# Last stage of a fused two-layer kernel: two FFN values move to the PSUM banks of P V, and the final sum moves up in VectorE's order

### What is the reference?

```python
def _L1_xattn_ref(queries, keys, values, Wq, bq, Wk, bk, Wv, bv, Wo, bo):   # 16 heads of 64
    q = split(queries @ Wq + bq); k = split(keys @ Wk + bk); v = split(values @ Wv + bv)
    attn = jnp.einsum('bhqd,bhkd->bhqk', q, k)
    attn = jax.nn.softmax(attn, axis=2) / jnp.sqrt(jnp.float32(HD))         # over the queries
    out = jnp.einsum('bhqk,bhkd->bhqd', attn, v)
    return out.transpose(0, 2, 1, 3).reshape(b, s, H * HD) @ Wo + bo

def _L1_ffn_ref(x, w1, w2):                      # inner width 512
    h = jax.nn.gelu(_bitlinear(x, w1), approximate=False)
    return _bitlinear(h, w2)                     # rounds rows of x to 8 bits, weights to -1, 0, 1

x = x + _L0_xattn_ref(_layernorm(x), ctx_1024, ctx_1024, ...)
x = x + _L0_ffn_ref(_layernorm(x), ...)          # 16 experts, top 2
x = x + _L1_xattn_ref(_layernorm(x), ctx_1024, ctx_1024, ...)
x = x + _L1_ffn_ref(_layernorm(x), L1_ffn_w1, L1_ffn_w2)
```

### What was edited?

The FFN's first product and the turned inner values are written to the two banks of P V (`ps_o`) in place of the two of `ps_r`, and ScalarE reads them there. The waits that guard the banks move along: the queries no longer wait for the readers of those two values, P V does, and the two values wait for P V's copies in place of those of queries and values. On VectorE the final sum stands behind the second half of the keys, ahead of the second mix, instead of behind the aggregated statistics.

```diff
+        h_flat = [ps_o[:, h, :, :].rearrange("p c s -> p (c s)") for h in range(2)]
@@ TensorE, queries
                         ge(pe, q_done, 2 * t - 1 + h)
-                        ge(pe, (h_done, hiT_done)[h], t - 1 + (HID, HI)[h])
@@ TensorE, P V
                     ge(pe, oT_done, 2 * t)
+                    ge(pe, hiT_done, t + 1 + HI)
+                    ge(pe, h_done, t + 1 + HID)
@@ TensorE, turned inner values and FFN's first product
                     pe.wait_ge(hi_done, t + 1)
-                    pe.wait_ge(q_done, 2 * upto(t, 2 - HI))
-                    pe.wait_ge(vd_done, 2 * (max(upto(t, 2 - HI), OWN) - PRE))
+                    pe.wait_ge(oT_done, 2 * upto(t, -HI))
                     ge(pe, hiT_done, t)
                     for c in range(FC):
-                        last = pe.transpose(ps_r[:, 1, P * c:P * c + P], hf[p][:, P * c:P * c + P], ident)
+                        last = pe.transpose(h_flat[1][:, P * c:P * c + P], hf[p][:, P * c:P * c + P], ident)
                     last.then_inc(hi_mm, 1)
...
                     pe.wait_ge(xiT_done, t + 1)
-                    pe.wait_ge(q_done, 2 * upto(t, 2 - HID) - 1)
-                    pe.wait_ge(vd_done, 2 * (max(upto(t, 2 - HID), OWN) - PRE) - 1)
+                    pe.wait_ge(oT_done, 2 * upto(t, -HID) - 1)
                     ge(pe, h_done, t)
-                    pe.matmul(ps_r[:, 0, :], xiT[p][:, :], wi[0][:, :], start=True, stop=True).then_inc(h_mm, 1)
+                    pe.matmul(h_flat[0], xiT[p][:, :], wi[0][:, :], start=True, stop=True).then_inc(h_mm, 1)
@@ ScalarE
-                    act.activation(hid[p][:, :], ps_r[:, 0, :], ACT.Gelu, scale=ds[p][:, :]).then_inc(h_done, 1)
+                    act.activation(hid[p][:, :], h_flat[0], ACT.Gelu, scale=ds[p][:, :]).then_inc(h_done, 1)
...
-                    act.activation(hiT[p][:, :, :], ps_r[:, 1, :].rearrange("p (c n) -> p c n", c=FC), ACT.Copy, bias=-MAGIC).then_inc(hiT_done, 1)
+                    act.activation(hiT[p][:, :, :], h_flat[1].rearrange("p (c n) -> p c n", c=FC), ACT.Copy, bias=-MAGIC).then_inc(hiT_done, 1)
@@ VectorE
                     keys(ts.at(1)[0], 1)
+                if ts.has(RES):
+                    t, p = ts.at(RES)
+                    v.wait_ge(y_mm, t + 1)
+                    v.wait_ge(ds2_done, t + 1)
+                    ge(v, st[p], ts.lap(RES) * 16)
+                    v.scalar_tensor_tensor(y[p][:, :], ps_w[:, P:2 * P], ds2[p][:, :], mid(x_all, t), ALU.mult, ALU.add).then_inc(y_done, 1)
                 if ts.has(3):
                     steps.passed(mix_0)
                     mix(1).then_inc(mixed, 1)
...
                     v.bn_aggr(mv[p][:, :], stat[p][:, :]).then_inc(mv_done, 1)
-                if ts.has(RES):
-                    t, p = ts.at(RES)
-                    v.wait_ge(y_mm, t + 1)
-                    v.wait_ge(ds2_done, t + 1)
-                    ge(v, st[p], ts.lap(RES) * 16)
-                    v.scalar_tensor_tensor(y[p][:, :], ps_w[:, P:2 * P], ds2[p][:, :], mid(x_all, t), ALU.mult, ALU.add).then_inc(y_done, 1)
```

### Where does the old version spend its time?

One profiled execution on the slowest core, in us unless ns is written; L12 is line 12 of the kernel. 1 busy time (PEld: TensorE's weight loads), 2 busy tenths in 40 slices (PEclk: granted clock), 3 DMA queues, 4 the chain that ended last, 5 costly groups with the idle time before them and its releaser, 6 DMA issues. The chain is left out here.

```text
span 782.3 us, 24404 instructions
## 1 busy us (share of the span) xinstructions
PE 653.4 (84%) x8474; PEld 545.4 (70%) x8474; DVE 608.0 (78%) x1908; ACT 521.8 (67%) x1170; POOL 484.5 (62%) x629
## 2 busy tenths in 40 slices
PE   0578977978878658899877879999999999999975
PEld 0457766766767445799856777888788788878853
DVE  6389999999999862486646778887888788878883
ACT  0679968868869226445433677778777877787763
POOL 3434446657657564354467887787778777876550
PEclk9999989889989859999997999999999999999985
DMA  6580001101110011455410001001100110010000
GB/s 168 163 295 29 22 21 35 42 28 42 35 31 19 22 39 33 116 144 156 130 34 15 16 22 30 23 23 29 30 23 22 30 29 23 22 30 21 7 9 18
DMA packets 52239, 39.67 MB, mean 51 GB/s; under 512 B 7192, under 2 KB 48792, under 8 KB 51736
## 3 DMA queue, kind: packets, MB, share of 16 engines
q1 hardware_dynamic: 35216, 24.07, 10.5%
q0 software_dynamic: 4096, 8.40, 3.5%
q10 hardware_dynamic: 12808, 5.65, 2.6%
HBM read 25.38 MB, written 12.71 MB: 49 GB/s over the span
## 5 line engine op out<-in xcount | busy, mean ns | idle before, releaser
L528 POOL TENSOR_TENSOR p_pr<-p_pr,p_rc 128x512 f32<-128x512 f32 x64 | 67.8, 1060 | 74.5 <-DVE p_rc L649 73.2
L481 ACT ACTIVATE p_qm<-ps_q,p_bqm,cst 128x128 f32<-128x128 f32 x256 | 92.9, 468 | 0.8
L1185 PEld LDWEIGHTS p_w<-l_wo,p_oT 128*128 128x128 f32 x512 | 67.7, 213 | 31.7 <-issue 22.6
L535 POOL DMA_INDIRECT slots_in<-p_x,idx_all x64 | 63.9, 998 | 31.8 <-DVE idx_all L635 16.9
L1185 PE MATMUL p_w<-l_wo,p_oT 128*128 128x128 f32 x512 | 73.0, 302 | 11.1 <-DVE p_y L1424 5.6
L1283 POOL DMA_INDIRECT p_gy<-slots_out,idx_all x64 | 67.5, 1055 | 19.9 <-issue 15.2
L341 PE MATMUL ps_s<-p_kb,p_qm 128*128 128x128 f32 x512 | 72.5, 303 | 0.0
L341 PEld LDWEIGHTS ps_s<-p_kb,p_qm 128*128 128x128 f32 x512 | 70.0, 219 | 0.0
L1334 DVE TENSOR_REDUCE p_mx<-p_s 128x8 f32<-128x512 f32 x64 | 43.8, 684 | 28.4 <-PE p_s L1125 28.4
L862 POOL COPY p_gus<-gu 128x256 f32 x80 | 34.0, 427 | 49.4 <-PE p_psg L878 39.8
L1142 PE MATMUL p_r<-p_xT,l_wq 128*128 128x128 f32 x512 | 63.0, 276 | 1.2 <-ACT p_xT L1240 0.7
(11 more groups left out here) (213 smaller groups left out, 1902.9 us busy)
## 6 DMA issues: line engine op xcount, KB each, us to landing
p_xe<-slots_in SPq DMA_DIRECT2D x80, 64.0 KB, 2.1
slots_out<-p_ye ACTq DMA_DIRECT2D x80, 64.0 KB, 2.0
p_cT<-in_ctx_twice SPq DMA_DIRECT2D x32, 128.0 KB, 2.0
x_all<-in_x SPq DMA_DIRECT2D x8, 256.0 KB, 6.1
out_x<-p_y SPq DMA_DIRECT2D x32, 64.0 KB, 1.6
p_cT<-in_ctx_turned SPq DMA_DIRECT2D x27, 64.0 KB, 1.9
slots_in<-p_zeros SPq DMA_DIRECT2D x1, 1024.0 KB, 5.1
gu<-in_L_ffn_gate_w SPq DMA_DIRECT2D x1, 1024.0 KB, 6.4
```

The lines of the kernel that those rows point to most:

```text
L481: last = act.activation(qm[p][:, :, j, :], ps_q[:, 0, :].rearrange("p (b s) -> p b s", b=2), ACT.Identity, bias=bqm[:, j:j + 1], scale=mas ...
L528: g.tensor_tensor(probs, probs, rc[p][:, 8 * b:8 * b + 8].unsqueeze(2).broadcast_to([P, 8, S]), ALU.mult).then_inc(pr_done, 1)
L535: g.indirect_dma_start(xbuf, bass.IndirectOffsetOnAxis(ap=idx_all[:, t, k:k + 1], axis=0), x2[:, t, :], None, bounds_check=ZERO - 1, oob_i ...
L1185: last = pe.matmul(ps_w[:, 0:D], oT[p][:, c, :, :], wo[:, c, :], start=(c == 0), stop=(c == HP - 1))
```

### What were the times without the change?

| what | number |
|---|---|
| median of 3 runs | 783.84 us |
| profiled execution, its own time | 784.27 us |
| span of the profiled execution | 782.3 us |
| mean granted clock of TensorE | 0.933 of full speed |
| TensorE busy, matmuls | 653.4 us (84%) |
| VectorE busy | 608.0 us (78%) |
| ScalarE busy | 521.8 us (67%) |
| GpSimd busy | 484.5 us (62%) |
| TensorE's part of the chain that ended last | 38% |
| TensorE busy in 480 to 510 us | 29.91 of 30 us |
| TensorE busy in 750 to 765 us, granted clock | 10.42 of 15 us, 0.68 |

### What was expected?

TensorE was taken to bound the last stage, one turn every 11.25 us. About 24 turns at 0.27 us give 6.5 us, the start about 0.7 us, closing turns take back part: 777.2 us, range 774.5 to 782.0 us.

### What happened to the run time?

Run time went down by 0.96%.

The kernel after the change takes 776.88 us, the median of 4 runs (775.57 to 777.34); the kernel before, in the same comparison, 783.94 us (783.4 to 785.37). The ratio is 0.9904, with a 95% interval from 0.9886 to 0.9923: faster by 7.1 us, with 1 outside the interval. The profiled execution took 777.34 us and spans 775.4 us.

What follows compares the result with a forecast made beforehand.

Steps and rivals of the forecast that it cites:

- the output product waits for the final sum: Last stage, TensorE: both use one PSUM bank, so the product stands 0.03 us and takes 2.02 us instead of 1.78 us.
- a product that is held by only 0.03 us gets shorter by 0.24 us: Output product in steady turns: no longer held, it gains the full 0.24 + 0.03 = 0.27 us a turn.
- the sum alone would run into the copies of the values: Turned inner values on TensorE: they wait for both copies, ending at 611.21 us; moving banks takes that wait away.
- the wait of the queries on the gelu: Queries on TensorE, last stage: the move to other banks takes this wait away too; no size given.
- the gain of a steady turn: Last stage: 0.27 us for each of about 24 turns, 6.5 us.
- The first turns: Start of the last stage: about 0.7 us of the product's 1.82 us wait goes, more if the clock stays up.
- The closing turns: End of the last stage: VectorE's small steps to GpSimd delayed by some 0.3 us, taking back part of the gain.
- The way to the slow side: GpSimd's chain, delayed 0.35 us a turn: if its loop outlasts TensorE's, turn grows 0.1 us, kernel 786.5 us; slower 0.08.

### Why was the prediction right, and which steps were off?

The forecast was 777.2 us (774.5 to 782.0) and the time is 776.88 us. Its sign, size and main mechanism held. The main cause: in the steady turns of the last stage three releases by other engines held TensorE at nearly the same length of turn, 11.2 us, through PSUM banks in which unrelated values lay together. They are the end of VectorE's final sum, which frees the bank of the output product; the end of ScalarE's copies of the values, which frees the bank of the transposes (the turned inner values); and the end of the gelu, which frees the bank of the queries. The change takes all three away, and TensorE then runs without a gap at 10.92 us. Over 24 turns that is 269.7 - 261.7 = 8.0 us. From 480 to 720 us TensorE is busy 240.00 us, 239.08 us before.

- That the output product waits for the final sum, and that this is the reason for its 2.02 us: right. With the sum left late, but the FFN's second product in another bank than the output product, the product took 1.78 us and the kernel 776.1 us, as fast as with the sum moved. The two share a bank and not an address. The Trainium skill, page PSUM — Partial Sum Buffer, section "PSUM bank collisions raise a hardware error", has the rule that makes such a wait needed: semaphores have to guard a PSUM bank (per 32 partitions of it), not an address. No run here left such a guard out; what the runs show is its price.
- Why a product that is held by only 0.03 us gets shorter by 0.24 us: the prediction took this from one turn, the last that makes values, and gave no mechanism. After the change the first weights are loaded at 606.99 us, under the value product that runs from 605.64 us; before, the load and the first matmul began together (609.56 and 609.59 us), when the values had ended. The same page of the Trainium skill, section "Engine vs sequencer instructions", says that a weight load may overlap matmuls in flight while matmuls keep their order; this trace agrees, with 0.43 us of lead. Held by the sum, the product lost that lead and the overlap of 0.16 us with the end of the values, and its first matmuls came slower (2.02 for 1.95 us in the timeline); held by the gelu, the queries lost as much: 2.02 us for 1.79 us.
- That the sum alone would run into the copies of the values, and that the move of banks takes this away: right, and stronger than thought. With the sum alone moved the kernel took 784.45 us, ratio 0.9999 (0.9974 to 1.0023). Ahead of that run the gain was put at 0.2 us a turn, because the transposes seemed to have room; their weights were loaded 0.23 us behind the copies before the change and 0.22 us behind them in that run, so there was none. The turn that the prediction leaned on shows it as well: behind the product of 1.78 us stood a gap of 0.05 us, which was read, and transposes of 0.63 in place of 0.48 us, which were not. Of the 0.27 us that the product gave back there, gap and transposes took 0.20 us. In that run the queries' wait on the gelu was left too, but they took 1.79 us, unheld; no run left the wait on the copies alone.
- With the banks moved alone the kernel took 779.63 us, ratio 0.9954 (0.9929 to 0.998). The product still took 2.02 us and the 24 turns gave 1.5 us; much of the rest goes with a higher granted clock, since at the same mean clock the two kernels lie some 2 us apart.
- That the wait of the queries on the gelu goes too: right, but the prediction put no price on it. It is a bound of its own. With the sum and the transposes moved, but not the FFN's first product, the turn was 11.20 us in the mean and the kernel took 782.26 us.
- The term that was mis-sized was the gain of a steady turn, put at 0.27 us for each of 24 turns, 6.5 us in all. It measured 11.24 - 10.92 = 0.32 us on the chain, 0.33 us in the mean, 8.0 us. The sum had left out the transposes (0.44 for 0.48 us).
- The first turns: about 0.7 us was forecast there, since the output product waited 1.82 us for the sum; the wait is 1.03 us now. The stretch up to the steady turns fell from 84.8 and 84.0 us (two profiles) to 82.0 and 83.4 us. Part of the scatter is TensorE's clock. In the kernel before that product took 3.65 us in one profile, near the lower of the two levels (1.2 GHz, a granted clock of 0.54), and 2.02 us in the other, at the upper one (2.4 GHz, 1.00), behind waits of 1.82 and 1.81 us. So the full clock after the change, 2.05 us for the product, can't be credited to it.
- The closing turns: the earlier sum was to delay VectorE's small steps to GpSimd by 0.3 us. They were: GpSimd's step on the scale of the FFN's input came 5.94 us behind the start of the last scores, 5.68 us before. It is lost in the scatter (34.7 and 35.5 us against 35.4 and 35.3 us).
- The way to the slow side, that the sum ahead of the mix lengthens GpSimd's chain beyond TensorE's: it did not bind. The chain of waits of a steady turn holds nothing of GpSimd's, at 10.92 us as at 11.24 us.

That the time lies within 0.3 us of the forecast is partly luck. In the profiles the last stage is shorter by 9.9 us in the mean (389.9 and 389.0 us before, 378.4 and 380.6 us after), and the timed runs gave 7.1 us; the kernel before alone scatters from 781.59 to 788.84 us in 23 runs. What the other 2.8 us are is not settled beyond that scatter.

### What carries over to other kernels?

When an engine is busy 29.9 of 30 us, still compare the same operation in a turn where its neighbours have less to do: here 1.78 us beside 2.02 us gave the hold away, while the chain of waits listed a gap of only 0.03 us. Before one wait is taken away, list every other release that comes within 0.3 us of its use in the same turn; here three of them held the turn at 11.17 to 11.25 us, moving the sum alone gave nothing, moving the banks alone 0.05 us a turn, and only both together 0.32 us. Either way out of a shared bank served: moving the late reader up, or giving its value another bank (776.1 us with the sum left late).

### What did the runs show of the hardware that was not expected?

- A release costs more than the gap it leaves. The group of matmuls behind it is longer by 0.15 to 0.24 us than the same group with its weights loaded ahead (0.63 for 0.44 to 0.48 us, 2.02 for 1.78 us, 2.02 for 1.79 us).
- The lag from a release to the weight load that waited for it is 0.11 us behind VectorE's final sum (609.45 to 609.56 us), 0.11 us behind ScalarE's gelu (601.02 to 601.13 us), and 0.22 to 0.23 us behind ScalarE's second copy of the values. So the longer lag is not ScalarE's as such. In the kernel's text the sum and the gelu are the last wait ahead of their group, while behind the wait on the copies one more wait stands, on the reader of the turned inner values. That this is the other 0.11 us is a reading; no run exchanged the two waits.
- In the first and closing turns the granted clock of TensorE falls to 1.2 GHz after some waits of 0.7 to 2.3 us, and the length of the wait alone doesn't decide it. Behind a wait of 1.22 us the last output product took 2.02 us with the banks alone moved (granted clock 1.00), behind 1.23 us it took 3.64 us in the kernel before (0.52), and behind 0.72 us 3.78 us after the change (0.50). That is 1.6 us and more in one product, and what decides it is not shown.
- The time of a run goes with its mean granted clock: of the 23 runs of the kernel before, the four at 0.939 to 0.944 took 781.59 to 781.83 us, the 11 at 0.927 to 0.931 took 783.6 to 788.84 us.
- The stages ahead of the change began the last one at 391.5 to 397.0 us in eight profiles, with the same code there. In the late one of the two that were compared (before and after the change) TensorE's matmuls waited 4.2 us in all, in five waits, for expert inputs that came by DMA; in the early one such a wait is not among those of 3.5 us in all and more. That this made it late is not shown.
